# A seven-layer network on one core: three-term products in the first feed-forward, a merged inner stream and reordered stage leads

**Trace summary.** One profiled execution on the slowest core, in us unless ns is written; L12 is line 12 of the kernel. 1 busy time (PEld: TensorE's weight loads), 2 busy tenths in 40 slices (PEclk: granted clock), 3 DMA queues, 4 the chain that ended last, 5 costly groups with the idle time before them and its releaser, 6 DMA issues. The chain is left out here.

```text
span 4393.8 us, 69685 instructions
## 1 busy us (share of the span) xinstructions
PE 3966.3 (90%) x27258; PEld 2110.3 (48%) x27258; DVE 2659.9 (61%) x4515; ACT 2073.1 (47%) x5389; POOL 1238.0 (28%) x1020
## 2 busy tenths in 40 slices
PE   7989878896899999999999999999999999996988
PEld 2544334342455555555555555555555555552543
DVE  2321247532777777768776877678767777774432
ACT  1222213121566555666566666555666656661232
POOL 0000000000533455326522653336523552330000
PEclk8999989897999999999999999999999999997899
DMA  1000000001200111002100110011100210000000
GB/s 62 1 22 1 12 20 1 20 0 34 66 18 18 40 39 37 16 16 59 32 18 13 52 47 18 18 30 50 35 16 16 59 35 13 18 18 32 1 23 19
DMA packets 70823, 114.50 MB, mean 26 GB/s; under 512 B 21676, under 2 KB 41320, under 8 KB 70248
## 3 DMA queue, kind: packets, MB, share of 16 engines
q1 hardware_dynamic: 70504, 110.11, 9.1%
HBM read 61.85 MB, written 4.19 MB: 15 GB/s over the span
## 5 line engine op out<-in xcount | busy, mean ns | idle before, releaser
L1866 POOL TENSOR_TENSOR l2f_by_token<-l2f_by_token,l2f_sin_part 128x512 f32<-128x512 f32 x384 | 508.4, 1326 | 1735.3 <-DVE l2f_sin_part L1731 1735.3
L41 PE MATMUL l2f_ps<-l2f_wqkv,l2f_xs 128*128 128x512 f32 x1152 | 677.9, 588 | 62.8 <-DVE l2f_sin_part L1731 36.4
L1944 ACT ACTIVATE l2f_by_token<-l2f_ps,l2f_neg_max 128x128 f32<-128x128 f32 x1536 | 547.3, 415 | 33.5 <-DVE l2f_neg_max L1739 33.5
L1872 POOL TENSOR_TENSOR l2f_by_token<-l2f_by_token,l2f_rnorm 128x512 f32<-128x512 f32 x384 | 409.9, 1098 | 204.1 <-ACT l2f_rnorm L1922 204.1
L42 PE MATMUL l2f_ps<-l2f_wqkv_low,l2f_xs 128*128 128x512 bf16 x1152 | 451.0, 392 | 0.0
L43 PE MATMUL l2f_ps<-l2f_wqkv,l2f_xs_low 128*128 128x512 bf16 x1152 | 448.9, 390 | 0.0
L1727 DVE TENSOR_TENSOR l2f_by_token<-l2f_ps,l2f_rotary 128x512 f32<-128x512 f32 x384 | 262.5, 684 | 199.6 <-ACT l2f_qk_squares L1911 195.5
L1911 ACT ACTIVATE l2f_qk_squares<-l2f_ps 128x512 f32<-128x512 f32 x384 | 222.0, 591 | 341.5 <-PE l2f_ps L43 341.5
L1944 ACT ACTIVATION_READ_ACCUMULATOR l2f_by_token<-l2f_ps,l2f_neg_max 128x1 f32 x1536 | 379.0, 255 | 0.0
L1586 PE MATMUL l2f_ps<-l2f_qT,l2f_wo 128*128 128x512 f32 x768 | 378.4, 615 | 0.0
L42 PE MATMUL l2f_ps<-l2f_lows,l2f_w 128*128 128x512 bf16 (+2 forms) x864 | 345.6, 400 | 0.0
(11 more groups left out here) (425 smaller groups left out, 7281.2 us busy)
## 6 DMA issues: line engine op xcount, KB each, us to landing
l2f_v_by_window<-l2f_v_by_window SPq DMA_DIRECT2D x168, 256.0 KB, 3.1
l2f_by_token<-in_L_ffn_Wqkv SPq DMA_DIRECT2D x72, 256.0 KB, 2.9
l2f_by_token<-in_L_ffn_W SPq DMA_DIRECT2D x36, 256.0 KB, 2.8
l2f_wo<-in_L_ffn_Wo SPq DMA_DIRECT2D x6, 1024.0 KB, 5.4
l2f_rotary<-in_rotary SPq DMA_DIRECT2D x6, 512.0 KB, 3.7
x<-in_xT SPq DMA_DIRECT2D x2, 1024.0 KB, 6.5
l0f_w<-in_L_ffn_W SPq DMA_DIRECT2D x2, 1024.0 KB
l1f_weights<-in_L_ffn_w SPq DMA_DIRECT2D x2, 1024.0 KB, 6.2
```

What stands on the lines that cost most here:

```text
L41: pe.matmul(out, weights[0].bitcast(F32R), moving[0].bitcast(F32R), start=start, stop=False)
L1866: pool.tensor_tensor(part, part, tsn[:, n % 2, :], ALU.add).then_inc(rope_ready.sem, 1)
L1872: pool.tensor_tensor(view, view, r, ALU.mult).then_inc(tok_ready.sem, 1)
L1944: ins = act.activation(prob[:, p % 2, (a2 * NT + t) * P:(a2 * NT + t + 1) * P], ps[:, h % 4, t * P:(t + 1) * P], ACT.Exp, bias=negmax[:, h ...
```

**Starting point.**

| quantity | value |
|---|---|
| median of the runs | 4396.53 us (4391.08 to 4400.5) |
| the profiled execution: time, span | 4395.61 us, 4393.8 us |
| busy over the span: PE, DVE, ACT, POOL | 90%, 61%, 47%, 28% |
| mean granted clock of TensorE | 0.956 |
| layer 0 feed-forward, 305 to 492 us: PE busy | 170.51 of 187 us |
| lead of the layer 1 cross-attention, 492 to 518 us: PE busy | 17.88 of 26 us |
| ternary feed-forward, its lead, 628 to 652 us: PE busy | 7.90 of 24 us |
| ternary feed-forward, its body, 652 to 832 us: PE busy | 152.39 of 180 us |
| from the end of the layer 2 cross-attention on, 1025 to 1158 us: PE busy, clock | 74.98 of 133 us, 0.73 |
| inner transformer, 1158 to 3965 us: PE busy, clock | 2649.09 of 2807 us, 0.99 |

**Computes.**

```python
# layer 0 feed-forward: base product plus a gated low-rank part, twice, relu between
def _mole(x, W, b, A, Bm, Rw):
    gates = softmax(einsum('bsd,de->bse', x, Rw))
    base = einsum('bsd,dh->bsh', x, W) + b
    z = einsum('bsd,edr->ebsr', x, A)
    zg = z * transpose(gates, (2, 0, 1))[..., None]
    return base + SCALING * einsum('ebsr,erh->bsh', zg, Bm)
h = relu(_mole(x, W1, b1, A1, B1, R1)); y = _mole(h, W2, b2, A2, B2, R2)
# layer 1 feed-forward: ternary weights, 8-bit activations, depthwise convolution, silu
scale = 1.0 / clip(mean(abs(w)), 1e-05); wq = clip(round(w * scale), -1, 1) / scale
# layer 2 feed-forward: six layers of local attention (16 heads of 64, windows of 64) and
# x + ffn(x), on a normalised copy of x whose result is added to x at the end
xn = (x - mu) / sqrt(var + 1e-05) * g + bln
hg = xn @ W1 + b1; a, gate = split(hg, 2); a * gelu(gate) @ W2 + b2
```

**Modification.** In `mole` the eight up and eight down products of each sequence run in three terms: ScalarE makes the high part of the weights W1 and of the normalised x, GpSimd that of W2 and of each hidden tile, and VectorE subtracts for the low parts. The two blocks around the inner transformer go into it: the four input norms run side by side, the first layer's weights are rounded on ScalarE while VectorE makes their low parts, each unit of the projection waits for its own two weight blocks, and the saved x is added inside the last pass. The inner norm takes two VectorE operations for each half instead of three, with two of the four at later places of the order. The ternary stage takes the means of its two weights apart, with the second one later, and issues two products of the next sequence earlier. The leads of the cross-attentions wait for each weight by itself, and the values use two sets of PSUM banks in turn.

```diff
@@ cross_attention
+    V_BANKS = (5, 0)
             def key(n):
                 if n == 0:
                     pe.wait_ge(ctx_loaded.sem, 64)
-                    pe.wait_ge(kv_loaded.sem, 64)
+                    pe.wait_ge(wk_loaded.sem, 32)
             def val_in(b):
-                if b:
-                    pe.wait_ge(v_taken.sem, v_taken.at(b))
+                if b == 0:
+                    pe.wait_ge(wv_loaded.sem, 32)
+                if b >= 2:
+                    pe.wait_ge(v_taken.sem, v_taken.at(b - 1))
...
-def enter_inner_stream(nc, K, saved):
...
-def leave_inner_stream(nc, K, saved):
...
@@ bitnet
+            if b + 1 < B:
+                extra[7] = [("up", b + 1, 0), ("up", b + 1, 1)] + extra[7] + [("largest", b, 0)]
...
-        order = [("mean", 0), ("var", 0), ("scale", 0), ("maxturn", 0, 0), ("sums", 0), ("spread", 0, 0),
-                 ("round", 0, 0, 0), ("round", 0, 0, 1), ("weights", 0, 0)]
+        order = [("mean", 0), ("wsum", 0, 0), ("var", 0), ("scale", 0), ("maxturn", 0, 0), ("wmean", 0, 0), ("spread", 0, 0),
+                 ("weights", 0, 0), ("round", 0, 0, 0), ("round", 0, 0, 1), ("up", 0, 0), ("up", 0, 1)]
...
@@ local_transformer
-            between = {(0, 2): ["mean"], (0, 4): ["var"], (0, 5): [("xn", 0)], (1, 1): [("xn", 1)], (1, 4): [("up", 0)],
+            between = {(0, 2): ["mean"], (0, 4): ["var"], (0, 5): [("xn", 0)], (1, 0): [("xn", 1)], (1, 1): [("xn_low", 0)], (1, 2): [("xn_low", 1)], (1, 4): [("up", 0)],
...
-                        dve.tensor_tensor(ln.xc[:, k, :], ln.xc[:, k, :], ln.rstd[:, :], ALU.mult).then_inc(scaled.sem, 1)
-                        dve.wait_ge(scaled.sem, scaled.at(it, k + 1))
-                        bias = gb[:, 1, k:k + 1].broadcast_to([P, T])
-                        dve.scalar_tensor_tensor(out=xn_full[:, :], in0=ln.xc[:, k, :], scalar=gb[:, 0, k:k + 1], in1=bias,
-                                                 op0=ALU.mult, op1=ALU.add).then_inc(biased_ready.sem, 1)
-                        dve.wait_ge(biased_ready.sem, biased_ready.at(it, k + 1))
+                        dve.scalar_tensor_tensor(out=ln.xc[:, k, :], in0=ln.xc[:, k, :], scalar=gb[:, 0, k:k + 1], in1=ln.rstd[:, :],
+                                                 op0=ALU.mult, op1=ALU.mult).then_inc(scaled.sem, 1)
+                    elif name == "xn_low":
+                        k = at[0]
                         dve.wait_ge(xn_high.sem, xn_high.at(it, k + 1))
-                        dve.tensor_tensor(xn_low[:, k, :], xn_full[:, :], xn[:, k, :], ALU.subtract).then_inc(xn_split.sem, 1)
+                        dve.scalar_tensor_tensor(out=xn_low[:, k, :], in0=ln.xc[:, k, :], scalar=gb[:, 1, k:k + 1], in1=xn[:, k, :],
+                                                 op0=ALU.add, op1=ALU.subtract).then_inc(xn_split.sem, 1)
...
+            center(0)
+            center(1)
+            center(2)
+            enter(0)
+            center(3)
+            enter(1)
+            dve.wait_ge(entered.sem, 1)
+            stage(0)
+            enter(2)
+            enter(3)
             scale_tables(0)
-            stage(0)
             for n, blk in enumerate(qkv_blocks):
-                split_block(0, n, blk, qkv_in, qkv_split)
+                low_block(n, blk)
...
@@ mole
+            for b in range(B):
+                for c in range(NH):
+                    pool.wait_ge(h_taken.sem, h_taken.at(b, c + 1))
+                    pool.tensor_tensor(h_high[:, c, :].bitcast(F32R), h[:, c, :], unit(T), ALU.mult).then_inc(h_high_ready.sem, 1)
...
             def up(b, c):
+                if c == 0:
+                    pe.wait_ge(xn_split.sem, xn_split.at(b, 1))
+                    if b == 0:
+                        pe.wait_ge(w1_split.sem, 1)
...
-                    pe.matmul(ps[:, UP_BANK + c % RG, :], w1[:, k, c * P:(c + 1) * P], ln.xn[:, k, :], start=k == 0, stop=False)
+                    split_matmul(pe, ps[:, UP_BANK + c % RG, :], (w1_high[:, k, columns], w1_low[:, k, columns]),
+                                 (xn_high[:, k, :], xn_low[:, k, :]), start=k == 0, stop=False)
...
-                pe.wait_ge(h_taken.sem, h_taken.at(b, c + 1))
+                pe.wait_ge(h_split.sem, h_split.at(b, c + 1))
```

More of the change, by code:

```diff
@@ L220, in cross_attention @@
         block = s.block()
-        n_loads = [0]
+        n_loads, n_vectors = [0], [0]
         def heads(b):
@@ L296, in _ @@
                         .then_inc(ctx_loaded.sem, 16)
[L297 to L300, removed]
+            sp.dma_start(wk[:, 0, :], w["wk"][0:P, :]).then_inc(wk_loaded.sem, 16)
+            sp.dma_start(wk[0:64, 1, :], w["wk"][P:DC, :]).then_inc(wk_loaded.sem, 16)
             if biased:
-                load(bq[:, :], w["bq"])
-                load(bk[:, :], w["bk"])
-                load(bv[:, :], w["bv"])
+                load_vector(bq[:, :], w["bq"])
+                load_vector(bk[:, :], w["bk"])
+                load_vector(bv[:, :], w["bv"])
             if scale_in is not None:
-                load(qscale[:, :], scale_in.rearrange("(a n) -> a n", a=1).broadcast_to([P, 1]))
-            load(bo[:, :], w["bo"])
+                load_vector(qscale[:, :], scale_in.rearrange("(a n) -> a n", a=1).broadcast_to([P, 1]))
+            load_vector(bo[:, :], w["bo"])
+            if ffn:
+                load_vector(b1[:, :], w["b1"])
+            sp.dma_start(wq[:, :, :], w["wq"].rearrange("(k p) n -> p k n", p=P)).then_inc(wq_loaded.sem, 16)
+            sp.dma_start(wv[:, 0, :], w["wv"][0:P, :]).then_inc(wv_loaded.sem, 16)
+            sp.dma_start(wv[0:64, 1, :], w["wv"][P:DC, :]).then_inc(wv_loaded.sem, 16)
             if ffn:
@@ L310, in _ @@
                 load(w2[:, :, :], w["w2"].rearrange("(k p) n -> p k n", p=P))
-                load(b1[:, :], w["b1"])
             else:
                 load(wo[:, :, :], w["wo"].rearrange("(k p) n -> p k n", p=P))
-            sp.wait_ge(kv_loaded.sem, 64)
+            sp.wait_ge(wk_loaded.sem, 32)
+            sp.wait_ge(wq_loaded.sem, 16)
+            sp.wait_ge(wv_loaded.sem, 32)
+            sp.wait_ge(vec_loaded.sem, n_vectors[0])
             sp.wait_ge(loaded.sem, n_loads[0])
@@ L423, in out @@
             def out(b, c):
+                if b == 0 and c == 0:
+                    pe.wait_ge(loaded.sem, n_loads[0])
                 pe.wait_ge(ot_taken.sem, ot_taken.at(b, c + 1))
@@ L431, in up @@
             def up(b, f):
+                if b == 0 and f == 0:
+                    pe.wait_ge(loaded.sem, n_loads[0])
                 if f == 0:
@@ L725, in slots @@
             if b == 0:
-                extra[1].append(("weights", 0, 1))
+                extra[1] += [("wsum", 0, 1), ("wmean", 0, 1), ("weights", 0, 1)]
             else:
-                extra[1].append(("largest", b - 1))
+                extra[1].append(("largest", b - 1, 1))
             if b + 1 < B:
@@ L754, in bitnet @@
                 order += extra[c]
-        order += [("largest", B - 1)] + [("down", B - 2, c) for c in range(NH)] + [("maxturn", B - 1, 1), ("spread", B - 1, 1)]
+        order += [("largest", B - 1, 1)] + [("down", B - 2, c) for c in range(NH)] + [("maxturn", B - 1, 1), ("spread", B - 1, 1)]
         order += [("update", B - 2)]
@@ L770, in _ @@
                 sp.dma_start(dst, src).then_inc(vec_loaded.sem, 16)
-            sp.wait_ge(loaded.sem, 32)
+            sp.dma_start(w[:, 1, :].rearrange("p (k n) -> p k n", k=NH), a["L1_ffn_w2"].rearrange("(k p) n -> p k n", p=P))\
+                .then_inc(loaded[1].sem, 16)
+            for n in range(2):
+                sp.wait_ge(loaded[n].sem, 16)
             sp.wait_ge(vec_loaded.sem, 32)
@@ L783, in _, with mean_of_weights @@
         def _(pe):
[L784 to L787 removed]
+            def mean_of_weights(n):
+                pe.wait_ge(ws_ready.sem, n + 1)
+                pe.matmul(ps[:, Y_BANKS[0], n:n + 1], K.mean[:, :], wsum[:, n:n + 1], start=True, stop=True).then_inc(wm_ready.sem, 1)
             def maxturn(b, n):
@@ L858, in _ @@
                     ln.pe_var(pe, b)
-                elif what == "sums":
-                    sums()
+                elif what == "wmean":
+                    mean_of_weights(*at)
                 elif what == "maxturn":
@@ L874, in _, with sum_of_weights, mean_of_weights @@
             dve.memset(hp[:, :, :], 0.0).then_inc(pads.sem, 1)
[L876 to L885, removed]
+            def sum_of_weights(n):
+                dve.wait_ge(loaded[n].sem, 16)
+                dve.tensor_reduce(wsum[:, n:n + 1], w[:, n, :], AX.X, ALU.add, apply_absolute_value=True).then_inc(ws_ready.sem, 1)
+            def mean_of_weights(n):
+                dve.wait_ge(wm_ready.sem, n + 1)
+                chained(w_step, dve.tensor_scalar(wmean[:, n:n + 1], ps[:, Y_BANKS[0], n:n + 1], 1.0 / HID, 1e-5, ALU.mult, ALU.max))
+                dve.reciprocal(winv[:, n:n + 1], wmean[:, n:n + 1]).then_inc(wmean_ready.sem, 1)
+                dve.wait_ge(wmean_ready.sem, n + 1)
```

(117 more changed lines are left out.)

104 lines of the change are left out of this document (59 added, 45 removed).

**Estimate beforehand.** The prediction took the kernel as bound by TensorE inside its stages and by chains of short dependent steps between them. Its terms, 52 + 10 + 12 + 15 + 13 + 15 = 117 us, gave 4280 us, between 4240 and 4318.

**Outcome.** New time over old: 0.972, so faster.

The changed kernel takes 4271.73 us (median of 4, 4265.2 to 4276.59), beside 4393.81 us for the kernel before on the same chip: a ratio of 0.972 (95% interval 0.9701 to 0.9739), about 122 us less. The profiled execution spans 4270.9 us, 122.9 less than before. The experiments ran on three chips, on which the kernel before took 4401 to 4403 us, so their ratios to it are compared. One profiled execution there, that of the last experiment, took 4329.27 us beside a median of 4290.32, with a lower granted clock in the first feed-forward and in the cross-attentions of layers 2 and 3 (0.81 and 0.72 in these two, 0.92 and 0.83 in the changed kernel); only its first stage and its leads are read.

A forecast was written before the change was run, and what follows sets the result against it.

The forecast's parts named there:

- Start of the inner transformer: Ahead of the inner transformer: norms side by side and rounding shared with ScalarE cut 80 us to 28, gaining 52.
- End of the inner transformer: Behind the transformer: of 12.9 us waiting for and adding saved x, about 10 go, the load hiding behind the last pass.
- First feed-forward: In `mole`: three-term products take about 21 us off TensorE, 9 are given back; net 12 us.
- Inner norm: In the inner transformer: VectorE saves about 1.3 us in each of 24 passes, counted as 15 us.
- Ternary stage: In the ternary lead: weight sums, 4.47 us, leave the chain and earlier products fill gaps; 13 us.
- Leads of the cross-attentions: Leads of four cross-attentions: 15 us gained, estimated from the idle 8 of 26 us in the table.
- The case for a slower kernel: Norm's new places delay rotation or feed-forward: 6 us in each of 24 passes, about 4440 us; slower 0.04.

The follow-up runs named there:

- the last experiment: Changed kernel with the first key product of all four cross-attentions waiting for keys' and values' weights together, two sets of value banks kept: ratio 0.974, median 4290.32 us.

**Why the prediction was right in its sum, and where its terms were off.**

The main cause of the 122 us is that TensorE stands idle less at the starts and ends of stages, and in the leads does less of its work at the low clock. Starting the inner transformer saves 45.0 us in the traces, its end 11.0, the four cross-attentions 36.3 (of which 5.4 in layer 3 are within what that stage varies by itself) and the ternary stage 19.5 us; the arithmetic of the first feed-forward saves 12.3 us and the inner norm nothing that can be measured. With the input norms alone put back in their own block the kernel lost some 37 us, with the old cross-attentions some 37 us, with the float32 feed-forward some 11 us, and with the old inner norm 3 us, within its uncertainty; the end and the ternary stage rest on the two traces alone. The forecast of 4280 us, 117 less, was met at 4271.73 us by terms that missed on both sides, so in part by luck.

- **Start of the inner transformer, 52 us forecast, 45.0 measured.** The mechanism was right: from the last update to the first rotation it took 83.8 us before, 80.0 with the norms one after the other in their own block again, and 39.1 in the changed kernel. The term was mis-sized because it took the first projection (28.0 us after the update, just the forecast 28) for the start. VectorE first passes all twelve weight blocks, which wait for their loads, and TensorE waits 6.10 us for the first rotation.
- **End of the inner transformer, 10 us forecast, 11.0 measured** (14.95 us before from the start of the last update to the next stage's first product, 3.97 after).
- **First feed-forward, 12 us forecast, 12.3 measured**, and 12.0 when float32 was put back: 20.9 us less TensorE work, for 21 forecast, and 9 of these given back: TensorE now waits 8.0 us for the squares of the norm (2.5 before) and 2.5 us for the split of W1. Which added work makes the squares late no run shows.
- **Inner norm, 15 us forecast, none measured.** This is the step that failed: "VectorE saves about 1.3 us in each of 24 passes [...] so I count 15". From the first pass's norm to the last pass's (23 passes) it took 2752.1 us before and 2754.8 after; over six traces with the shorter norm it took 2751.8 to 2757.2, and 2757.0 with the old norm put back. The waits were mostly moved, and the clock took the rest.

In a pass of before, TensorE waits 1.55 us for a rotation and 2.42 for ScalarE; in one after, 0.74 and 2.60 us, both for rotations. The second wait after, in the trace of the changed kernel:

```profile
1232.02 4.05 POOL L1885 TENSOR_TENSOR l2f_by_token<-l2f_by_token,l2f_rnorm 128x512 f32<-128x512 f32 x4 [0.81 <-ACT l2f_rnorm L1935]
```

```profile
1231.18 0.74 DVE L1778 SCALAR_TENSOR_TENSOR l2f_centered<-l2f_centered,l2f_ln_gain_bias,l2f_rstd 128x512 f32<-128x512 f32 x1
...
1234.99 1.62 DVE L1778 SCALAR_TENSOR_TENSOR l2f_centered<-l2f_centered,l2f_ln_gain_bias,l2f_rstd 128x512 f32<-128x512 f32 x1
1237.89 0.69 DVE L1697 TENSOR_TENSOR l2f_by_token<-l2f_ps,l2f_rotary 128x512 f32<-128x512 f32 x1 [1.27 <-ACT l2f_qk_squares L1924]
```

```profile
1236.65 0.72 ACT L1994 ACTIVATE l2f_xn_high<-l2f_centered,l2f_ln_gain_bias 128x512 fp32r<-128x512 f32 x1 [3.49 <-DVE l2f_centered L1778]
1237.28 0.58 ACT L1924 ACTIVATE l2f_qk_squares<-l2f_ps 128x512 f32<-128x512 f32 x1
```

```profile
1239.23 0.79 PE L41 MATMUL l2f_ps<-l2f_wqkv,l2f_xs 128*128 128x512 f32 x1 [2.60 <-DVE l2f_sin_part L1701]
```

The second norm operation takes 1.62 us instead of 0.74 beside the four operations of GpSimd, in all 23 of these passes. The Trainium skill, page "SBUF — State Buffer", section "SBUF: two separate sides", says that a VectorE operation with two SBUF inputs and a GpSimd operation that reads SBUF take turns on a shared port pair, each holding it for its whole length; this trace agrees, as the slow operation ends at 1236.61, after GpSimd's fourth at 1236.07. Behind it ScalarE waits 3.49 us to round this half and only then makes the squares, VectorE waits 1.27 us for the squares, and TensorE 2.60 us for the rotation. Over fourteen passes, before and then after (sums of length and busy time):

```profile
sum 1679.39, PE 1586.94 PEld 881.82 DVE 1241.92 ACT 1011.86 POOL 709.58; mean PE 113.35 PEld 62.99 DVE 88.71 ACT 72.28 POOL 50.68
```

```profile
sum 1678.37, PE 1594.13 PEld 886.37 DVE 1218.76 ACT 1011.50 POOL 697.71; mean PE 113.87 PEld 63.31 DVE 87.05 ACT 72.25 POOL 49.84
```

VectorE works 23 us less, 1.65 a pass where 1.3 was forecast. TensorE is idle 8.2 us less (92.45 to 84.24), but its same work takes 7.2 us longer. Two passes of the kernel before show where that comes from, with the same work and waits and another clock:

```profile
1691.28:1811.13 119.85, 113.68 (x966) 63.29 (x964) 85.81 (x143) 72.08 (x203) 38.21 (x33) 0.99 0.07 17
1811.13:1929.54 118.41, 112.24 (x965) 62.55 (x964) 85.83 (x144) 72.07 (x203) 38.24 (x33) 1.00 0.07 17
```

Where the clock drops to 1.2 GHz behind the wait, the pass is 1.4 us longer. The changed kernel has such drops in more of its passes: 19 of 23, against 12 before. Over the six traces with the shorter norm it is 18 to 23, and 16 with the old norm put back. That they cancel the shorter wait is read from the traces; that the norm isn't worth 15 us, the run with the old norm shows.

- **Ternary stage, 13 us forecast, 19.5 measured.** Mis-sized: in the lead, 14.3 us, the forecast counted the 4.47 us of weight sums and missed that ScalarE waited for the convolution's vectors until 623.90 us, before it made the norm's squares. Without that wait they start 3.2 us behind the first norm product instead of 8.3. The remaining 5.2 us fell in the body, where two products of the next sequence now come earlier; no run took these apart.
- **Leads of the cross-attentions, 15 us forecast, 36.3 measured.** The largest miss. The forecast counted idle time, and not the clock at which the work beside it ran. In the first lead the clock fell for 20.5 us before and for 27.3 us with the old cross-attentions put back, and did not fall in the changed kernel; the stage took 296.3, 298.3 and 276.5 us. With the old wait for keys and values alone it took 279.5 us, with one set of banks for the values alone 282.1. In layers 1 and 2 the banks are most of the gain: with one set they took 121.9 and 203.5 us, for 120.7 and 205.6 before and 115.3 and 199.9 in the changed kernel. In layer 3 the stage as a whole varies too much to tell, but in all three layers the first eight query products took 4.9 to 6.3 us with one set, in every trace, and 3.70 with two.

The case for a slower kernel, six us lost in each pass, didn't come: the passes changed by 0.1 us each.

**What to carry to other kernels.**

Time the start of each stage to the operation that its steady state waits for, here VectorE's first rotation and not TensorE's first product. In a lead that is bound by short waits, count the work beside the waits at the clock that the rows show: in the first lead, closing 2 us of a longer wait and three gaps of 1.29 us gave back some 20 us. An engine that works less frees TensorE only if nothing else in its queue, or in the queue of the engine that feeds it, ends at the same time.

**What the runs showed of the hardware.**

- In the leads of layers 1 to 3, three gaps of 0.65 to 0.83 us between the value products stood ahead of a fall of the clock in all nine leads that had them, in three kernels: the eight query products behind took 4.9 to 6.3 us. In the fifteen leads of five kernels without the gaps they took 3.70 us.
- In the first lead, with a TensorE wait of 8 us and three of 1.29 us well behind it, the clock fell at 53 to 58 us for 20 to 27 us in two traces of two, eight value products took 8.1 us instead of 4.29, and the stage took some 20 us longer. With either of the two alone, in one trace each, there was no such fall.
- The same pass with the same 2.4 us wait ran at either clock from one pass to the next, 118.4 or 119.9 us; the same code of the last cross-attention took 159 to 174 us over four traces. For such a stage a difference of 10 us in one trace is no evidence; the 23 passes together stayed within 2752 to 2757 us in all eight traces.
- A three-term product took 0.69 us between starts where a float32 product took at most 0.89, and over 128 of them TensorE's busy time fell by 20.9 us, 0.16 us for each.
